# Layer norms by token with bn_stats, written-out loops, and three mixing sums on GpSimd in a two-layer RWKV kernel

**Profile.** The page is one execution under the profiler, slowest core; times in us unless marked ns, Lnnn a source line. Parts: engine busy times, 40 slices in busy tenths (PEclk is TensorE's granted clock), DMA queues, the critical chain, the costliest instruction groups (busy, mean ns, idle before and its releaser), DMA issues.

```text
span 1571.1 us, 22951 instructions
## 1 busy us (share of the span) xinstructions
PE 1339.8 (85%) x8384; PEld 1166.0 (74%) x8384; DVE 1343.0 (85%) x1027; ACT 634.0 (40%) x1182; POOL 580.1 (37%) x516
## 2 busy tenths in 40 slices
PE   4887878989898997989899897989889898976576
PEld 3865667968697886969788786968779696965375
DVE  2269799999989999899989999898989999998921
ACT  2312235353354544344453535335353533534233
POOL 0035343343344343343434334343433343454300
PEclk9998989999999999999999999999999999998788
DMA  7235463636546364765536383553636354464210
GB/s 305 78 101 152 106 171 81 174 108 156 141 118 166 101 172 116 234 182 145 159 102 203 79 254 103 134 159 99 176 82 166 107 143 141 118 171 134 85 47 12
DMA packets 257431, 215.28 MB, mean 137 GB/s; under 512 B 107184, under 2 KB 240432, under 8 KB 255024
## 3 DMA queue, kind: packets, MB, share of 16 engines
q1 hardware_dynamic: 205104, 191.81, 42.8%
q10 hardware_dynamic: 52224, 22.02, 5.5%
HBM read 177.05 MB, written 36.70 MB: 136 GB/s over the span
## 4 chain that ended last, share of the span: by engine, by line
PE 40%; DVE 36%; issue 15%; ACT 6%; ACTq 1%; DMA 1%; DVEq 0%; SPq 0%
PE ps_x L496 22%; DVE ring L730 15%; DVE ring L737 8%; PE ps_m L529 5%; PE ps_m L514 5%; PE ps_m L487 3%; DVE xm L717 3%; PE ps_w L579 2%; PE ps_x L538 2%; DVE std_a L688 1%; DVE xm L702 1%; PE ps_x L545 1%; ACT L904 1%; DVE x L790 1%; ACTq L989 1%
## 5 line engine op out<-in xcount | busy, mean ns | idle before, releaser
L477 POOL TENSOR_TENSOR ring<-key,v_rep 128x888 f32<-128x888 f32 x256 | 531.2, 2075 | 30.1 <-DMA v_rep<-v_chan 29.8
L730 DVE TENSOR_TENSOR_SCAN ring<-ps_d,ring 128x896 f32<-128x896 f32 x256 | 514.9, 2011 | 20.9 <-ACT ps_d L904 20.9
L475 POOL COPY ring<-s 128x8 f32<-128x8 f32 x256 | 60.9, 238 | 870.9 <-DVE ring L737 823.3
L737 DVE TENSOR_TENSOR ring<-ring,rec 128x896 f32<-128x896 f32 x256 | 285.0, 1113 | 1.4
L579 PE MATMUL ps_w<-ring,con 128*32 128x224 f32 x2048 | 127.4, 368 | 42.2 <-DVE ring L737 42.2
L904 ACT ACT_TABLE_LOAD x94 | 120.6, 1283 | 89.6 <-PE ps_x L496 46.8
L529 PE MATMUL ps_m<-lor,lora 128*128 128x224 f32 x640 | 139.1, 360 | 12.7 <-ACT lor L904 10.1
L529 PEld LDWEIGHTS ps_m<-lor,lora 128*128 128x128 f32 x640 | 117.2, 190 | 29.5 <-ACT lor L904 16.6
L717 DVE TENSOR_TENSOR xm<-ps_m,sx 128x896 f32<-128x896 f32 x80 | 85.8, 1073 | 56.3 <-PE ps_m L529 56.3
L496 PE MATMUL ps_x<-xk,w_fk 128*128 128x224 f32 x512 | 106.8, 370 | 26.7 <-DVE xk L807 25.7
L496 PEld LDWEIGHTS ps_x<-xk,w_fk 128*128 128x128 f32 x512 | 101.0, 200 | 33.0 <-DVE xk L807 30.5
(11 more groups left out here) (82 smaller groups left out, 2040.5 us busy)
## 6 DMA issues: line engine op xcount, KB each, us to landing
v_rep<-v_chan SPq DMA_DIRECT2D x1024, 112.0 KB, 2.7
v_chan<-v_x ACTq DMA_DIRECT2D x16, 448.0 KB, 3.3
v_head<-v_x ACTq DMA_DIRECT2D x32, 224.0 KB, 5.1
v_bh<-v_head SPq DMA_DIRECT2D x16, 448.0 KB, 4.1
g_mid<-gate ACTq DMA_DIRECT2D x16, 448.0 KB, 3.0
gate<-g_mid SPq DMA_DIRECT2D x16, 448.0 KB, 3.7
o_head<-o_bh SPq DMA_DIRECT2D x16, 448.0 KB, 2.6
o_ch<-o_head SPq DMA_DIRECT2D x16, 448.0 KB
```

The lines of the kernel that those rows point to most:

```text
L475: nc.gpsimd.tensor_copy(tile_of(i)[:, :, :, 0], s0[p][:, :, b, jp * PAIR:(jp + 1) * PAIR]).then_inc(kv_done, 1)
L477: nc.gpsimd.tensor_tensor(tile_of(i)[:, :, :, 1:T], over_pair(key[p], b, 0, T - 1), v_rep[:, n % VRING].rearrange("p q (j t) -> p q j t", ...
L730: nc.vector.tensor_tensor_scan(state, decay, state, 0.0, ALU.mult, ALU.add).then_inc(scanned, 1)
L737: tt(tile_of(i), tile_of(i), over_pair(rec[parity(s)], i // PER_SEQ, 0, T), ALU.mult).then_inc(read_done, 1)
```

**Old kernel.**

| | before |
|---|---|
| median of 3 runs | 1568.61 us (1566.66 to 1568.82) |
| profiled execution, its own time | 1572.91 us |
| span of its profile | 1571.1 us |
| TensorE busy (matmul) | 1339.8 us, 85% |
| VectorE busy | 1343.0 us, 85% |
| ScalarE busy | 634.0 us, 40% |
| GpSimd busy | 580.1 us, 37% |
| granted TensorE clock, mean | 0.958 |
| VectorE, the six passes of the two norms (centring, reciprocal, scaling) | 123.4 us over 16 steps |
| TensorE, the four norm sums of a step | 123.5 us over 16 steps |
| chain that ended last | TensorE 40%, VectorE 36%, issue 15%, ScalarE 6% |

**Computes.**

```python
xa = _ln(x, ln1_w, ln1_b)
sx = concat([state[:, 1:2] - xa[:, :1], xa[:, :-1] - xa[:, 1:]], axis=1)
xxx = tanh((xa + sx * maa_x) @ maa_w1).reshape(b, l, 5, DM)
xxx = einsum('blfd,fde->blfe', xxx, maa_w2)
xm = xa[:, :, None] + sx[:, :, None] * (maa_stack + xxx)      # five mixings
xk, xw, xv, xr, xg = (xm[:, :, j] for j in range(5))
w = exp(-exp(time_decay + tanh(xw @ td_w1) @ td_w2))
r, k, v, g = xr @ Wr.T, xk @ Wk.T, xv @ Wv.T, silu(xg @ Wg.T)
# scan over the tokens, per head: a = k v^T; out = r (u * a + s); s = a + w * s
og = groupnorm_per_head(out) * gn_w + gn_b
x1 = x + og * g @ Wo.T
xc = _ln(x1, ln2_w, ln2_b)
sx2 = shifted difference of xc
xk2, xr2 = xc + sx2 * ffn_maa_k, xc + sx2 * ffn_maa_r
return x1 + sigmoid(xr2 @ Wfr.T) * (square(relu(xk2 @ Wfk.T)) @ Wfv.T)
```

**Modification.** Both layer norms are computed with tokens on partitions: x comes from DRAM as 112 tokens by 2 times 512 channels, VectorE takes mean and variance by `bn_stats` and `bn_aggr`, ScalarE scales and shifts with a factor per partition, TensorE transposes the result into channels in `ps_x`, and ScalarE applies the weights while it reads PSUM. The products with Wo, Wfr and Wfv give tokens on partitions too (their input is the stationary side, the weight the moving one with 512 columns), so the residual and the gating stand in the same layout. Of the five sums `xm = xm + xa`, numbers 0, 2 and 3 move to GpSimd, after its units 13, 1 and 4. The hardware loops are gone: every slot is written out. The order of the pieces in each list changes with it, and x is stored and loaded later in the slot.

```diff
+MIX_ADDS = ((1, 1, 2), (4, 1, 3), (13, 2, 0))
...
         @block.gpsimd
         def _(pool):
+            def mix_add(s, n):
+                pool.wait_ge(mix_read, nth(MIX, s, n + 1))
+                nc.gpsimd.tensor_tensor(by_seq(xm[n % 2][:, :]), by_seq(xm[n % 2][:, :]), now(xa), ALU.add).then_inc(xm_ready[n], 1)
...
+                    for at, ahead, m in MIX_ADDS:
+                        if i == at:
+                            do(mix_add, s + ahead, m)
...
         @block.tensor
-            def norm_sums(ps, src):
-                for c in range(CH):
-                    mm = nc.tensor.matmul(ps[:, 0:N], mean_w, cols(src, c), start=(c == 0), stop=(c == CH - 1))
-                return mm
+            def product_by_token(w, src, signal, free):
+                for b in range(NB):
+                    free(b)
+                    for c in range(CH):
+                        mm = nc.tensor.matmul(ps_x[0:T, b, 0:E], seq_cols(src, c, b), w[:, c, :],
+                                              start=(c == 0), stop=(c == CH - 1))
+                    mm.then_inc(signal, 1)
+            def turn(src, signal, free):
+                for h in range(2):
+                    free(h)
+                    for c in range(2 * h, 2 * h + 2):
+                        for b in range(NB):
+                            mm = nc.tensor.transpose(chunk(ps_x, c)[:, b * T:(b + 1) * T],
+                                                     src[0:T, b * E + c * P:b * E + (c + 1) * P], ident[0:T, 0:T])
+                    mm.then_inc(signal, 1)
...
-                product(wo, o_ch, wo_done, ...)
+                product_by_token(wo, o_ch, wo_done, ...)
...
-                do(a_mean_mm, s + 2)
                 do(receptance_mm, s + 1)
+                do(a_turn_mm, s + 2)
                 do(sum_mm, s, 3)
-                do(a_var_mm, s + 2)
                 do(wo_mm, s - 1)
+                do(lora_mm, s + 2)
                 do(sum_mm, s, 4)
                 do(bonus_mm, s)
+                do(mix_mm, s + 2, 0)
                 do(gate_mm, s + 1)
                 do(sum_mm, s, 5)
-                do(c_mean_mm, s - 1)
-                do(lora_mm, s + 2)
-                do(mix_mm, s + 2, 0)
-                do(c_var_mm, s - 1)
-                do(sum_mm, s, 6)
+                do(c_turn_mm, s - 1)
                 do(mix_mm, s + 2, 1)
                 do(decay_mm, s + 2)
+                do(sum_mm, s, 6)
                 do(mix_mm, s + 2, 2)
                 do(sum_mm, s, 7)
...
-            for s in range(FIRST_SLOT, LOOP_FROM):
-                slot(s)
-            with pe.Fori(0, LOOP_PAIRS) as k:
-                for n in range(2):
-                    slot(Step(k, 2, LOOP_FROM + n))
-            for s in range(LOOP_FROM + 2 * LOOP_PAIRS, LAST_SLOT + 1):
+            for s in range(FIRST_SLOT, LAST_SLOT + 1):
                 slot(s)
...
         @block.vector
-            def a_centre(s):
-                tt(by_row(xn_a), by_row(x_a), over_chunks(ps_m[:, 0, 0:N]), ALU.subtract).then_inc(a_centred, 1)
-            def a_reciprocal(s):
-                nc.vector.reciprocal(std_a[:, :], std_a[:, :]).then_inc(a_rstd, 1)
-            def a_norm(s):
-                tt(by_row(xn_a), by_row(xn_a), over_chunks(std_a[:, :]), ALU.mult).then_inc(a_normed, 1)
+            def statistics(s, src, stat, mv, stats, var):
+                for b in range(NB):
+                    nc.vector.bn_stats(stat[0:T, b, :], tokens(src, b)).then_inc(stats, 1)
+                for b in range(NB):
+                    dve.wait_ge(stats, nth(2, s, b + 1))
+                    nc.vector.bn_aggr(mv[0:T, b, :], stat[0:T, b, :]).then_inc(var, 1)
+            def factors(s, std, mv, sd, rs, nm, rstd, scaled):
+                nc.vector.reciprocal(rs[0:T, :, 0], sd[0:T, :, 0]).then_inc(rstd, 1)
+                stt(out=nm[0:T, :, 0], in0=mv[0:T, :, 0], scalar=-1.0, in1=rs[0:T, :, 0], op0=ALU.mult, op1=ALU.mult).then_inc(scaled, 1)
...
                 do(mix_mul, s + 1, 2)
-                do(mix_add, s + 1, 2)
                 do(w_mean, s - 1)
+                do(w_centre, s - 1)
...
         @block.scalar
-            def a_square(s):
-                act_on(sq_a[:, :], xn_a[:, :], ACT.Square).then_inc(a_squared, 1)
+            def a_normalise(s):
+                for b in range(NB):
+                    act_on(tokens(x_a, b), tokens(x_a, b), ACT.Identity, scale=rs_a[0:T, b, 0:1], bias=nm_a[0:T, b, 0:1]).then_inc(a_normed, 1)
+                for h in range(2):
+                    act.wait_ge(a_turned, nth(2, s, h + 1))
+                    for c in range(2 * h, 2 * h + 2):
+                        ins = act_on(now(xa, c), by_seq(chunk(ps_x, c)), ACT.Identity, scale=pa[:, LN1_W, c:c + 1],
+                                     bias=pa[:, LN1_B, c:c + 1])
+                    ins.then_inc(xa_ready, 1)
```

More of the change, by code:

```diff
@@ L149, in rwkv_kernel @@
         xm = [sb(f"xm{i}", P, W4) for i in range(2)]
-        sq_a = xm[1]
+        xx = xm[1]
         lor = sb("lor", P, 2 * N)
-        std_a = sb("std_a", P, N)
-        tdt = std_a[0:DD, :]
         gate = sb("gate", P, W4)
         att_st = sb("att_st", P, CH * NB)
+        sta = sb("sta", P, NB, 11)
+        stat_a, mv_a, sd_a, rs_a, nm_a = (sta[:, :, i:j] for i, j in ((0, 6), (6, 8), (8, 9), (9, 10), (10, 11)))
         wdec = [sb(f"wdec{i}", P, CH, NB, T) for i in range(2)]
@@ L169, in rwkv_kernel @@
         ovar = sb("ovar", P, TH)
-        ostd = sb("ostd", P, TH)
+        ostd = osum
         o_ch = sb("o_ch", P, W4)
-        x1 = sb("x1", P, W4)
+        x1 = sb("x1", P, NB * E)
         own = sb("own", P, 2, CH)
-        xn_c = sb("xn_c", P, W4)
+        xn_c = sb("xn_c", P, NB * E)
         xc = sb("xc", P, CH * NB, TX)
         xr = sb("xr", P, W4)
-        xk = sb("xk", P, W4)
-        std_c = xn_a[:, 0:N]
+        xk = sb("xk", P, NB * E)
+        kk = sb("kk", P, W4)
+        stc = sb("stc", P, NB, 11)
+        stat_c, mv_c, sd_c, rs_c, nm_c = (stc[:, :, i:j] for i, j in ((0, 6), (6, 8), (8, 9), (9, 10), (10, 11)))
         ffn_st = sb("ffn_st", P, CH * NB)
@@ L203, in cols, with tokens, seq_cols @@
             return a[:, c * N:(c + 1) * N]
+        def tokens(a, b=None):
+            return a[0:T, :] if b is None else a[0:T, b * E:(b + 1) * E]
+        def seq_cols(a, c, b):
+            return a[:, c * N + b * T:c * N + (b + 1) * T]
         def part(a, h):
@@ L267, in rwkv_kernel @@
         gn_done, y_ready, wo_done, wo_kept, x1_ready = sem("gn_done"), sem("y_ready"), sem("wo_done"), sem("wo_kept"), sem("x1_ready")
-        c_mean, c_centred, c_squared, c_var = sem("c_mean"), sem("c_centred"), sem("c_squared"), sem("c_var")
-        c_std, c_rstd, c_normed, xc_ready = sem("c_std"), sem("c_rstd"), sem("c_normed"), sem("xc_ready")
+        c_stats, c_var, c_std, c_rstd, c_scaled, c_normed, c_turned, xc_ready = (
+            sem(n) for n in ("c_stats", "c_var", "c_std", "c_rstd", "c_scaled", "c_normed", "c_turned", "xc_ready"))
         xk_ready, xr_ready = sem("xk_ready"), sem("xr_ready")
@@ L447, in _ @@
                         do(load_o, t - 1)
-                    if n == 8 and t > -2:
-                        do(load_x, t + 3)
                     if n == 9:
-                        do(store_x, t - 2)
                         do(load_v_bh, t + 1)
                     if n == 10:
+                        do(store_x, t - 2)
+                        if t > -2:
+                            do(load_x, t + 3)
                         do(load_residual, t - 1)
@@ L461, in _ @@
         def _(pool):
+            def mix_add(s, n):
+                pool.wait_ge(mix_read, nth(MIX, s, n + 1))
+                nc.gpsimd.tensor_tensor(by_seq(xm[n % 2][:, :]), by_seq(xm[n % 2][:, :]), now(xa), ALU.add).then_inc(xm_ready[n], 1)
+            for s, n in ((0, 0), (0, 2), (0, 3), (1, 0)):
+                mix_add(s, n)
             for s in range(STEPS):
@@ L498, in product, with a_turn_mm, c_turn_mm @@
                     mm.then_inc(signal, 1)
[L500 to L507, removed]
+            def product_by_token(w, src, signal, free):
[13 more added lines that the diff above has]
+                    mm.then_inc(signal, 1)
+            def a_turn_mm(s):
+                pe.wait_ge(a_normed, nth(2, s, 2))
+                turn(x_a, a_turned, lambda h: after(pe, (s - 1, rec_ready, 2, h + 1)))
+            def c_turn_mm(s):
+                pe.wait_ge(c_normed, nth(2, s, 2))
+                turn(xn_c, c_turned, lambda h: after(pe, (s + 2, gate_ready, 2, h + 1), (s, wo_kept, 2, h + 1)))
             def lora_mm(s):
                 pe.wait_ge(xx_ready, nth(1, s, 1))
+                earlier(pe, s, 1, mix_read, MIX, MIX)
                 pe.wait_ge(lora_loaded, 16 * (layer(s) + 1))
@@ L513, in lora_mm @@
                     for c in range(CH):
-                        mm = nc.tensor.matmul(ps_m[0:ROWS, 0, m * N:(m + 1) * N], w1[:, c, m * ROWS:(m + 1) * ROWS], cols(sq_a, c),
```

(116 more changed lines are left out.)

142 lines of the change are left out of this document (61 added, 81 removed).

**Outcome.** New time over old: 1.0734, so slower.

The changed kernel takes 1682.87 us (median of 4 runs, 1679.83 to 1685.08) against 1567.63 us for the kernel before (four runs too, one more than above): a ratio of 1.0734, interval 1.0714 to 1.0755. It is 115 us slower. VectorE has 105 us less work than before. TensorE has fewer instructions (7360, 8384 before) and is busy as long, 1343.0 against 1339.8 us, at a lower mean clock (0.898, 0.958 before). Both wait more.

What follows compares the result with a forecast made beforehand. VectorE (81.5 of 88 us busy) was taken as tighter than TensorE (80.1), TensorE as tighter afterwards; of 7.2 us off VectorE per step 5 arrive, 16 times 5 is 80 us, giving 1489 us, from 1440 to 1540.

Steps and rivals of the forecast that it cites:

- TensorE's waits in the norm chains shrink: TensorE at the layer norms: its waits there, 23 us in one row, were to get smaller.
- The other side: TensorE held by the shared PSUM tile or a GpSimd sum: 6 us more waits per step, about 1585 us; slower 0.09.
- the forecast's shortened step of 82.6 us: Whole kernel: the step period was to fall from 87.6 us to near 82.6 us.
- 7.2 us of VectorE work off a step: VectorE per step: norm passes 7.7 and mixing sums 3.6 us go, about 4.1 us added; net 7.2 us off.
- A statistics pass: VectorE, norms: four added passes per step at 0.7 us each, from the 0.61 us of a 448-wide pass.
- the eight tiny instructions: VectorE: eight added instructions per step at about 0.1 us each.
- the three products in the token layout: TensorE: 1024 instead of 896 columns per input chunk, 6.4 to about 7.0 us each, 1.8 us more per step.
- 3.2 to 6.4 us a step on the transposes: TensorE: sixteen transposes per step, one or two instructions each at 0.2 us, cost 3.2 to 6.4 us.
- 5 of the 7.2 us arrive: Whole step: of 7.2 us taken off VectorE, 5 us were to shorten the period, 80 us over 16 steps.
- the tighter engine: TensorE after the change: net 2.7 us off to 0.5 us on, staying near 79 us per step, tighter than VectorE.
- the three sums on GpSimd: Three mixing sums of 1.20 us leave VectorE, 3.6 us a step; GpSimd has room at some 2.1 us each.

Runs made afterwards that it cites:

- run 27: Not a run's number: in the changed kernel with the gate's eviction ahead of the second norm, 1597.76 us, 27 of 86 us are the transposes' wait.

**Why the prediction was wrong.**

**The main cause.** In the changed kernel TensorE waits about 9 us in every step at the transposes of the second layer norm. They need the norm and an empty `ps_x`. The norm's statistics stand on VectorE behind the product of mixing 0, which may not start before TensorE has ended the gate product; the gate's eviction from `ps_x` stands on ScalarE behind the norm. So TensorE waits for a chain over three in-order lists that its own gate product starts. Call the changed kernel with the statistics and factors put ahead of the product of mixing 0 the mended kernel: no instruction is added or removed, and it took 1538.5 us instead of 1682.9. The 115 us of loss turned into 29 us of gain over the kernel before. TensorE's wait at these transposes fell from 140.6 to 20.8 us over the run, and its wait ahead of the feed-forward key product, which needs the same norm a slot later, from 73.2 to 15.5 us; against that, its wait for tiles of the scan's ring grew from 35.3 to 89.5 us. With the gate's eviction alone put ahead of the norm on ScalarE, the changed kernel took 1597.8 us, and TensorE still waited 113.6 us at the transposes, now for the norm. Both links cost time.

**The clock added to the price.** Behind a 9.15 us wait TensorE's granted clock was 0.50, the 1.2 GHz level, and the key product behind the next wait of 4.2 us ran at 0.72 on average, so in part at that level; in the mended kernel both stretches ran at 1.00. TensorE was busy for 1343.0 us in the changed kernel and 1307.2 us in the mended one, for the same instructions: 36 us of the 145 us between their spans are lower clock, the rest is waiting. The Trainium skill, page "TensorE: Matmul & The Clock Gate", part 1, says that the gate has two states, 1.2 GHz after idleness and 2.4 GHz after sustained activity. The trace agrees: 0.50 and 1.00 are what the windows show, and 0.72 is a mean over both.

**Step by step.**
- The forecast had the time fall from 1568 to 1489 us; it rose to 1683. The step that failed is the assumption that TensorE's waits in the norm chains shrink. Ahead of its four norm sums TensorE waited 66 us in all before; at the transposes that took their place it waited 155.2 us in the changed kernel, 140.6 of them at the second norm's. The work was priced and the new order of the lists was not read: which instruction stands in front of the norm's, and what that one waits for.
- The other side was named as well: in-order waits on the one PSUM tile that transposes, evictions and projections share, and a GpSimd sum that holds the decay product. The tile was only the last link: with the gate's eviction out of the way, 7.1 us a step of waiting for the norm were left. The decay product waited for GpSimd 1.4 us in the whole run. This case was given a chance of 0.09 and 6 us a step on top of the forecast's shortened step of 82.6 us; the step took 95.8 us, 13.2 us above it.
- The forecast took 7.2 us of VectorE work off a step: right within 0.6. It fell from 1343.0 to 1237.9 us, 6.6 us a step. A statistics pass took 0.68 us, 0.7 expected; the eight tiny instructions took 1.4 us together, 0.8 expected.
- It put 1.8 us a step on the three products in the token layout. They take 343.6 us against 304.9 us, 2.4 us a step. Their 1024 columns for 896 would alone make 7.3 us of 6.4, where it had taken 7.0; 7.2 were measured. It put 3.2 to 6.4 us a step on the transposes. They are one instruction each and took 36.7 us in the mended kernel, 2.3 us a step, below that range.
- It had 5 of the 7.2 us arrive: this failed even in the mended kernel. Its span is 35 us shorter than before, and TensorE's busy time is 33 us shorter, with its remaining time about the same (228.8 against 231.3 us). VectorE had 93 us less work, but its idle time rose from 228 to 286 us. The time kept step with TensorE's 2 us, and 28 us of work put back on VectorE did not lengthen it (next point). The forecast called TensorE the tighter engine after the change and then still took most of the gain from the VectorE sum.
- It had the three sums on GpSimd bring 3.6 us a step. In the changed kernel, putting them back cost 21 us (1.3 us a step). In the mended kernel it cost nothing: 1531.3 us with the sums on VectorE, 1538.5 us with them on GpSimd, and the intervals of the two ratios overlap slightly.
- The loops: written out in the otherwise unchanged kernel before, they gave 11 us (1557.1 us). The forecast had no term for them.

The parts in medians, added in this order: written-out loops -11 us; the norms and products by token with their lists, the second norm ahead of mixing 0 and the sums on VectorE, -26 us (1557.1 to 1531.3); the sums on GpSimd +7 us; the second norm's place behind mixing 0 +144 us. Together +115 us. Another order gives other parts: with the second norm still behind mixing 0, the sums on GpSimd are worth -21 us.

Open: why TensorE's idle time is about 220 to 230 us in all the good orders. In the mended kernel 89.5 us of it are waits for tiles of the scan's ring (42.2 before), 41.9 us stand ahead of the low-rank mixing product (51.1 before) and 35.3 us at the transposes (66 us ahead of the norm sums before), and no run took these apart. Why the written-out loops gain is open too, and so is how much of the 7 us of the sums is slower VectorE work beside GpSimd and how much is changed waits.

**What to carry to other kernels.**

When a change reorders in-order lists, follow the new chain from the last instruction of an engine back to the same engine before pricing any work. Where such a chain starts and ends at the fullest engine, the engine waits in every step for its length less the work that it can do meanwhile, here 9.15 of 10.1 us. Most of the loss showed in one row, idle time of 140.6 us ahead of a group of 27.7 us, and moving two small pieces ahead of one blocked product took it down to 20.8 us. A new wait of TensorE can cost more than its length, as the clock fell behind the long ones here: 36 of 145 us. And the gain of a change is to be taken from the engine that is tighter after it: here 93 us less VectorE work came with 35 us less span.

**What the hardware showed beyond what I expected.**

When the gate's eviction went ahead of the norm, the wait at the transposes shrank by 1.7 us a step and the step became 5.7 us shorter (95.8 to 90.1 us). Over the run 27 of the 86 us are that wait, 19 us the wait ahead of the key product and 27 us the key product's own time: in one step it kept the full clock behind a 2.9 us wait, where in the changed kernel it had run at 0.72 behind a 4.2 us one.

A VectorE product of two SBUF tiles beside GpSimd work can take almost three times as long, and which of the two engines is held depends on which starts first. These are the timelines of VectorE and of GpSimd in the mended kernel (start us, us); L762 is the read, the product of a scanned tile with r, L755 the scan, L472 a mixing sum and L490 the product that fills a tile of the ring:

```profile
755.36 1.08 DVE L762 TENSOR_TENSOR ring<-ring,rec 128x896 f32<-128x896 f32 x1
756.36 2.02 DVE L755 TENSOR_TENSOR_SCAN ring<-ps_d,ring 128x896 f32<-128x896 f32 x1
758.41 2.92 DVE L762 TENSOR_TENSOR ring<-ring,rec 128x896 f32<-128x896 f32 x1
...
764.17 1.07 DVE L762 TENSOR_TENSOR ring<-ring,rec 128x896 f32<-128x896 f32 x1
```

```profile
755.53 2.70 POOL L472 TENSOR_TENSOR xm<-xm,xa 128x896 f32<-128x896 f32 x1 [5.74 <-DVE xm L742]
758.17 0.19 POOL L488 COPY ring<-s 128x8 f32<-128x8 f32 x1
758.32 2.06 POOL L490 TENSOR_TENSOR ring<-key,v_rep 128x888 f32<-128x888 f32 x1
```

The read at 755.36 starts just before the sum of mixing 0: the read takes its usual 1.08 us, and the sum takes 2.70 us, where later ones in the same step take 1.92. The product for the ring follows at once. The next read starts 0.1 us behind that product, takes 2.92 us and ends at 761.3, 0.95 us after the product has ended. The read at 764.17 has no GpSimd instruction beside it and takes 1.07 us. In the mended kernel 16 reads of 256, about one a step, take 2.9 us, and each of them starts 0.1 us behind a ring product; what they take above 1.08 us adds up to 29 us. In the changed kernel there are three, and none where the sums are on VectorE. The Trainium skill, page "GPSIMD Engine Reference", section "Specifications", says that GpSimd's SBUF interfaces are shared with VectorE and that instructions with two SBUF inputs contend for them; these rows agree.
